# First layer normalisation with its centring split, and the third stage's weight products moved beside it

### What is the reference?

```python
def _L1_conv_ref(x, ...):              # second layer
    ...
    wy = _conv1x1(y, W_w, W_b)
    mean = wy.mean(axis=(0, 2, 3), keepdims=True)
    var = wy.var(axis=(0, 2, 3), keepdims=True)
    wy = (wy - mean) * jax.lax.rsqrt(var + 1e-05)
    wy = wy * bn_gamma[None, :, None, None] + bn_beta[None, :, None, None]
    return wy + x

def _L2_attn_ref(x, w_qkv, w_proj, b_proj):   # third layer, x is _ln_t(t)
    B, N, C, H = (4, 1024, 128, 8)
    qkv = (x @ w_qkv).reshape(b, n, 3, H, c)
    ...
    attn = jnp.einsum('bhqc,bhkc->bhqk', q, k) * SCALE
    ...
    out = jnp.einsum('bhqk,bhkc->bhqc', attn, v)
    return out @ w_proj + b_proj

def _ln_t(v, eps=1e-05):
    m = jnp.mean(v, axis=-1, keepdims=True)
    s = jnp.var(v, axis=-1, keepdims=True)
    return (v - m) / jnp.sqrt(s + eps)
```

### What was edited?

The foldings leave the first stage. One is made ahead of the second stage's last weighting, one behind it, the other two within the first normalisation. PE's twenty idle products at the end of the second stage, and those in the first normalisation, go.

The first normalisation no longer centres `XO`. With C for the centring matrix and the batch normalisation's scale s and shift h per channel, C(X + s WY + h) is summed in PSUM as C X, before the barrier of the second stage, and (C s) WY behind it, with `centre_s` as the scaled matrix; C h is one column, added where PSUM is read. The batch statistics are aggregated behind the barrier. The pixel order of the third stage is made where `XN` is written. `XO` itself is made by GpSimd.

The first half's inverse deviation is taken as soon as its variance is there, and the first two products of the third stage, which read the first half alone, are issued ahead of the barrier between the normalisation and that stage.

The core of the diff:

```diff
-        FOLD_AT = (11, 26)
+        MASKS_AT = 11
+        FOLDS = (0, 2, 1, 3)
+        DEV0, VAR0 = 2, 6
...
-                    if b >= 2:
-                        pe.wait_ge(w3l_ready, 2)
...
-                    if n in FOLD_AT:
-                        fold(FOLD_AT.index(n))
...
+            def fold(n):
+
+                piece = FOLDS[n]
+                k, j = divmod(piece, 2)
+                for h in range(4):
+                    head = 4 * j + h
+                    right = wqkvT[:, 1, head, :] if k == 0 else wproj[:, head, :]
+                    mm = pe.matmul(ps[:, n % 2, h * P:(h + 1) * P], wqkvT[:, 2 * k, head, :], right, start=True, stop=True)
+                mm.then_inc(w3_mm, 1)
...
+                    if u == NT:
+                        wait_loaded(pe, 2)
+                        pe.wait_ge(f_exp, 4 * (NT - 1))
+                        fold(0)
...
-                idle(20, 0)
+                fold(1)
+                pe.wait_ge(f_exp, 4 * NT)
+                pe.wait_ge(centre_ready, 1)
+                for i, x in enumerate(BOTH):
+                    pe.matmul(ps[:, DEV0 + i, :], centre[:], X[:, x], start=True, stop=False)
...
+            def first_norm(k):
+
+                tiles = TT // P
+                pe.wait_ge(w3l_ready, 1)
+                fold(2)
+                pe.wait_ge(centre_ready, 2)
+                for i in range(2):
+                    for part in range(2):
+                        mm = pe.matmul(ps[:, DEV0 + i, part * 2 * P:(part + 1) * 2 * P], centre_s[:], WY[:, 0, part, i, :],
+                                       start=False, stop=(part == 1))
+                        if i == 0 and part == 0:
+                            pe.wait_ge(bn_ready, 1)
+                            pe.matmul(ps[:, 4, 0:1], centre[:], bshift[:], start=True, stop=True).then_inc(shift_mm, 1)
+                    mm.then_inc(mean_mm, 1)
+                for i in range(2):
+                    pe.wait_ge(sq_done, i + 1)
+                    for m in range(tiles):
+                        mm = pe.matmul(ps[:, VAR0 + i, m:m + 1], sq[:, i, m * P:(m + 1) * P], avg[:, 0:1], start=True, stop=True)
+                    mm.then_inc(var_mm, 1)
+                for i in range(2):
+                    pe.wait_ge(rstd_ready, i + 1)
+                    for m in range(tiles):
+                        mm = pe.matmul(ps[:, 4 + i, m * P:(m + 1) * P], rstd[:, i, m:m + 1].broadcast_to([P, P]), ident[:],
+                                       start=True, stop=True)
+                    mm.then_inc(rb_mm, 1)
+                pe.wait_ge(w3l_ready, 2)
+                fold(3)
+                pe.wait_ge(xl_done, 1)
+                for n in range(EARLY_MADE):
+                    make(n)
...
+                for n in range(EARLY_MADE, made):
                     make(n)
+                pe.wait_ge(w3l_ready, 4)
...
+                    if n == NT + 1:
+                        low_fold(0)
...
                 link(ins)
+                end_stage(dve, k)
                 dve.bn_aggr(bmv[:], bst[:].rearrange("p t s -> p (t s)")).then_inc(bmv_ready, 1)
                 dve.wait_ge(bstd_ready, 1)
                 link(dve.reciprocal(bscale[:], bstd[:]))
                 link(dve.tensor_tensor(bscale[:], bscale[:], bng[:, 0:1], ALU.mult))
+                dve.tensor_scalar(centre_s[:], centre[:], bscale[:], None, ALU.mult).then_inc(centre_ready, 1)
                 link(dve.tensor_tensor(bshift[:], bmv[:, 0:1], bscale[:], ALU.mult))
                 dve.tensor_tensor(bshift[:], bng[:, 1:2], bshift[:], ALU.subtract).then_inc(bn_ready, 1)
 
-                for i in range(NB):
-                    dve.wait_ge(bn_out, i * P // TT + 1)
-                    x = slice(i * P, (i + 1) * P)
-                    hf, part, at = i // 4, i // 2 % 2, slice(i % 2 * P, (i % 2 + 1) * P)
-                    blocks = "p (j x y) -> p j x y"
-                    dve.tensor_tensor(XO[:, x].rearrange("p (y j x) -> p j x y", y=BS, x=BS),
-                                            X[:, x].rearrange(blocks, y=BS, x=BS),
-                                            WY[:, 0, part, hf, at].rearrange(blocks, y=BS, x=BS), ALU.add)
-                end_stage(dve, k)
+                dve.wait_ge(shift_mm, 1)
+                dve.tensor_copy(cshift[:], ps[:, 4, 0:1]).then_inc(bn_ready, 1)
+                low_fold(1)
+
+            def low_fold(n):
+
+                dve.wait_ge(w3h_ready, n + 1)
+                low(dve, w3l[:, FOLDS[n], :], ps[:, n % 2, :], w3h[:, FOLDS[n], :]).then_inc(w3l_ready, 1)
...
-                    dve.tensor_copy(dev[:, i, :], ps[:, i, :])
+                    if c == 0:
+                        dve.tensor_scalar(dev[:, i, :], ps[:, DEV0 + i, :], cshift[:], None, ALU.add)
+                    else:
+                        dve.tensor_copy(dev[:, i, :], ps[:, i, :])
+                    if c == 0 and i == 0:
+                        dve.wait_ge(std_done, 1)
+                        dve.reciprocal(rstd[:, 0, :], nstd[:, 0, :]).then_inc(rstd_ready, 1)
...
+                            blocks = "p (i x y) -> p i x y"
+                            dve.tensor_tensor(dst[:, x].rearrange("p (i y x) -> p i x y", y=BS, x=P // BS),
+                                              dev[:, i, :].rearrange(blocks, y=BS, x=P // BS),
+                                              ps[:, 4 + i, :].rearrange(blocks, y=BS, x=P // BS), ALU.mult).then_inc(xn_done, 1)
...
+                low_fold(2)
+                low_fold(3)
...
+            def high_fold(n):
+
+                act.wait_ge(w3_mm, n + 1)
+                act.activation(w3h[:, FOLDS[n], :], ps[:, n % 2, :], ACT.Copy).then_inc(w3h_ready, 1)
...
+                    if n == NT:
+                        high_fold(0)
...
+                early_sqrt()
+                end_stage(act, k)
                 act.wait_ge(bmv_ready, 1)
                 act.activation(bstd[:], bmv[:, 1:2], ACT.Sqrt, bias=eps5[:]).then_inc(bstd_ready, 1)
-                act.wait_ge(bn_ready, 1)
-                for hf in range(2):
-                    wy = WY[:, 0, :, hf, :]
-                    act.activation(wy, wy, ACT.Identity, bias=bshift[:], scale=bscale[:]).then_inc(bn_out, 1)
-                end_stage(act, k)
+                high_fold(1)
+                high_fold(2)
...
+                        act.wait_ge(bn_ready, 2)
+                        act.activation(sq[:, i, :], ps[:, DEV0 + i, :], ACT.Square, bias=cshift[:]).then_inc(sq_done, 1)
...
+                        high_fold(3)
...
+                end_stage(pool, k, low_taps)
...
+                pool.wait_ge(bn_ready, 1)
+                for hf in range(2):
+                    for part in range(2):
+                        at = hf * TT + part * 2 * P
+                        ins = pool.tensor_scalar(XO[:, at:at + 2 * P].rearrange("p (a y x) -> p a x y", y=BS, x=P // BS),
+                                                 WY[:, 0, part, hf, :].rearrange("p (a x y) -> p a x y", y=BS, x=P // BS),
+                                                 bscale[:], bshift[:], ALU.mult, ALU.add)
+                link(ins)
+                whole = XO[:].rearrange("p (i y x) -> p i x y", y=BS, x=P // BS)
+                pool.tensor_tensor(whole, whole, X[:, 0:N].rearrange("p (i x y) -> p i x y", y=BS, x=P // BS), ALU.add)
```

More of the change, by code:

```diff
@@ L211, in build @@
         bshift = sb("bshift", [P, 1], where=sB)
+        cshift = sb("cshift", [P, 1], where=sB)
+        centre_s = sb("centre_s", [P, P], where=sB)
         sB.close()
@@ L390, in build @@
         p1_out = [sem("p1_out0"), sem("p1_out1")]
-        wy_mm, wy_out, bmv_ready, bstd_ready, bn_ready, bn_out = (sem(n) for n in (
-            "wy_mm", "wy_out", "bmv_ready", "bstd_ready", "bn_ready", "bn_out"))
+        wy_mm, wy_out, bmv_ready, bstd_ready, bn_ready, shift_mm = (sem(n) for n in (
+            "wy_mm", "wy_out", "bmv_ready", "bstd_ready", "bn_ready", "shift_mm"))
         mean_mm, sq_done, var_mm, std_done, xn_done, xh_done = (sem(n) for n in (
@@ L502, in build @@
         FIRST_MADE = [("q", 0, 7), ("v", (0, 0), 6), ("v", (1, 0), 5), ("v", (2, 0), 4)]
+        EARLY_MADE = 2
         MADE = FIRST_MADE + [piece for s in range(TILES) for piece in made_at(s)]
@@ L669, in project @@
                     mm.then_inc(pj0_mm, 1)
[L671 to L680, removed]
                 def scores(n):
@@ L735, in theta @@
                     elif b == 1:
-                        pe.wait_ge(w3l_ready, 4)
+                        pe.wait_ge(pj0_out, PIECES * B)
                     else:
@@ L862, in stage2, with make @@
                         transposes(u)
-                idle(20, 0)
+                fold(1)
[3 more added lines that the diff above has]
+                    pe.matmul(ps[:, DEV0 + i, :], centre[:], X[:, x], start=True, stop=False)
+                end_stage(pe, k)
+            def make(n):
+                kind, what, bank = MADE[n]
+                wait(pe, pc_low, made_before(n))
```

(52 more changed lines are left out.)

### Where does the old version spend its time?

One profiled execution on the slowest core, in us unless ns is written; L12 is line 12 of the kernel. 1 busy time (PEld: TensorE's weight loads), 2 busy tenths in 40 slices (PEclk: granted clock), 3 DMA queues, 4 the chain that ended last, 5 costly groups with the idle time before them and its releaser, 6 DMA issues.

```text
span 567.7 us, 11584 instructions; the slowest of 8 cores (558.8 to 567.7 us)
## 1 busy us (share of the span) xinstructions
PE 527.8 (93%) x4462; PEld 406.3 (72%) x4462; DVE 374.8 (66%) x707; ACT 344.6 (61%) x681; POOL 209.7 (37%) x229
## 2 busy tenths in 40 slices
PE   2789999999999978999999999999999999898897
PEld 2577887787754536788899888886754697675685
DVE  3686756656666544777777666763657489628985
ACT  3366665665555764777676566655656584328785
POOL 3454445444324650232332222335010349006933
PEclk9999999999999998999999999999989999959999
DMA  8932222211200000000000000100550000000300
GB/s 206 298 116 58 58 60 73 62 59 58 62 1 10 2 1 0 1 0 3 1 1 2 1 1 1 47 30 1 148 171 0 1 2 0 2 1 24 125 1 19
DMA packets 12286, 24.23 MB, mean 43 GB/s; under 512 B 4304, under 2 KB 5928, under 8 KB 11848
## 3 DMA queue, kind: packets, MB, share of 16 engines
q1 hardware_dynamic: 12232, 23.49, 13.9%
HBM read 22.95 MB, written 0.28 MB: 41 GB/s over the span
## 4 chain that ended last, share of the span: by engine, by line
PE 75%; DVE 10%; ACT 5%; issue 4%; POOL 2%; PEldq 1%; DMA 1%; PEld 1%; SPq 1%; DVEq 0%; POOLq 0%; ACTq 0%
PE ps L314 11%; PE ps L315 10%; PE ps L316 10%; PE ps L958 6%; PE ps L714 5%; PE ps L691 5%; DVE moe_hl L310 4%; PE ps L726 3%; PE ps L702 3%; PE ps L877 2%; PE ps L660 1%; PEldq L439 1%; PE ps L888 1%; PE ps L819 1%; DMA wmaskf<-in_wmask 1%
## 5 line engine op out<-in xcount | busy, mean ns | idle before, releaser
L2275 POOL TENSOR_SCALAR prob<-prob,rsum 128x128 f32<-128x128 f32 (+3 forms) x64 | 47.8, 747 | 128.4 <-DVE rsum L1536 128.4
L310 DVE TENSOR_TENSOR pTl<-ps,pTh 128x512 fp32r<-128x512 f32 (+2 forms) x96 | 50.3, 551 | 46.2 <-ACT pTh L2038 45.9
L1877 ACT ACTIVATE uT<-ps,gshift,grstd 128x1024 f32<-128x1024 f32 (+1 forms) x32 | 36.9, 1152 | 47.3 <-PE ps L714 47.2
L2206 POOL TENSOR_TENSOR prob<-prob,sum 128x512 f32<-128x512 f32 x32 | 34.3, 1072 | 73.9 <-DVE sum L1389 73.9
L2038 ACT ACTIVATE pTh<-ps 128x512 fp32r<-128x512 f32 (+2 forms) x96 | 43.7, 490 | 24.8 <-PE ps L958 24.4
L2029 ACT ACTIVATE prob<-ps,nmax 128x128 f32<-128x128 f32 (+3 forms) x64 | 47.6, 744 | 8.3 <-DVE nmax L1530 8.1
L310 DVE TENSOR_TENSOR moe_hl<-moe_h,moe_hh 128x512 fp32r<-128x512 f32 x48 | 47.8, 1021 | 7.1 <-ACT moe_hh L2110 5.5
L1371 DVE TENSOR_REDUCE max<-ps 128x8 f32<-128x512 f32 x32 | 22.0, 688 | 43.5 <-PE ps L691 43.4
L1530 DVE TENSOR_REDUCE nmax<-ps 128x1 f32<-128x128 f32 (+3 forms) x64 | 47.9, 748 | 0.2 <-PE ps L948 0.2
L958 PE MATMUL ps<-ident,prob 128*128 128x128 f32 x288 | 43.2, 277 | 0.9 <-POOL prob L2275 0.8
L691 PEld LDWEIGHTS ps<-k,qm 64*64 64x64 f32 x1024 | 32.7, 136 | 10.9 <-issue 10.9
(11 more groups left out here) (337 smaller groups left out, 1378.6 us busy)
## 6 DMA issues: line engine op xcount, KB each, us to landing
xwin<-in_xwin SPq DMA_DIRECT2D x32, 256.0 KB, 2.7
moe_w<-in_moe_w SPq DMA_DIRECT2D x2, 2048.0 KB, 13.3
X<-in_x SPq DMA_DIRECT2D x4, 512.0 KB, 9.1
moe_cb<-rows SPq DMA_DIRECT2D x4, 512.0 KB, 6.1
wqkvT<-in_wqkv SPq DMA_DIRECT2D x1, 1536.0 KB, 13.0
moe_w<-in_moe_w SPq DMA_DIRECT2D x2, 512.0 KB
taps<-in_taps SPq DMA_DIRECT2D x1, 928.0 KB
wmaskf<-in_wmask SPq DMA_DIRECT2D x1, 768.0 KB
```

The lines of the kernel that those rows point to most:

```text
L310: return eng.tensor_tensor(dst, whole, high.bitcast(F32), ALU.subtract)
L1877: act.activation(dst.rearrange("p h s q -> p s h q"), src.rearrange("p u (m h q) -> p (u m) h q", h=H0, q=QB), ACT.Identity, bias=gshift[: ...
L2275: pool.tensor_scalar(pr, pr, rsum2[:, s % 4:s % 4 + 1], 1.0, ALU.mult, ALU.mult).then_inc(nm_done, 1)
```

### What were the times without the change?

| what | value |
|---|---|
| time, median of 3 runs | 568.18 us (from 567.74) |
| the profiled execution's own time | 569.47 us |
| its span, slowest core (core 5) | 567.7 us |
| spans of the 8 cores | 558.8 to 567.7 us |
| PE / PEld busy | 93% / 72% of the span |
| DVE / ACT / POOL busy | 66% / 61% / 37% |
| granted TensorE clock, mean | 0.975 of full speed |

### What happened to the run time?

New time over old: 0.9882, so faster.

| | before | after |
|---|---|---|
| median time | 568.5 us | 562.2 us |
| profiled execution: time / slowest core's span | 569.47 / 567.7 us | 560.01 / 558.2 us |
| spans of the 8 cores | 558.8 to 567.7 us | 552.0 to 558.2 us |
| first stage, first to last transpose, median of 8 cores | 137.05 us | 132.9 us |
| joint, median of 8 cores | 18.6 us (20.3 on two) | 16.6 us (on all) |

The ratio of the times is 0.9882, with a 95% interval of 0.9861 to 0.9904: 6.7 us less, between 5.5 and 7.9. The medians are over all executions, the ratio leaves out those in which a whole die ran at a lower clock. Both stretches are read off all 8 traced cores of a kernel.

What follows compares the result with a forecast made beforehand. PE was taken to bound the first stage around the foldings, and waits to bound the joint. 568.2 - 3.8 - 2.8 = 561.6 us, with 0.4 us allowed for the unseen: 562.0 us, between 558.5 and 566.0.

Steps and rivals of the forecast that it cites:

- The first stage: Around both foldings PE is always busy; taking two foldings out gives 2 x 1.8 us plus 0.2 us knock-on, 3.8 us.
- Places for the foldings: From second into third stage: two foldings fit into PE's waits; one behind the last weighting costs 0.95 us.
- Statistics held back by the barrier: End of second stage: folding and centring of X move the barrier to near 210.9, holding batch statistics back some 1.9 us.
- The joint: Last weighting to third stage: centring 2.0 us for 3.16, first product 3.7 us earlier; 2.8 us reaches the end.
- What DVE then owed: Start of third stage: low parts of two foldings, about 1.4 us, ahead of the first pieces' own, partly hidden.
- The rest of the normalisation counted as before: After the first square, near 213.9: all as before but for the first half alone, first product near 220.5.
- Two products issued ahead of the barrier: Start of third stage: first product, counted for the first half alone, near 220.5, 3.7 us earlier.
- The way to a slower kernel: Joint into third stage: clock stays low without idle products, GpSimd and DVE slow each other; 10 us, 571.5 us; slower 0.03.
- The other part: Within the slower case: GpSimd and DVE slow each other on the new strided forms; no size of its own.

### Why was the prediction right, and where its sum was off?

The forecast was 562.0 us, between 558.5 and 566.0, and the time is 562.2 us. The main cause is the one it put first: the foldings stood in a stage in which PE is never idle, and in the second stage and the first normalisation they stand, nearly all, where PE waited. The first stage shrank from 137.05 to 132.9 us (median of the 8 traced cores), 4.1 us, and nothing grew for it: the stretch from that stage to the second's last weighting kept its 44.8 us. The rest is the joint between that last weighting and the third stage's first score, 18.6 us before and 16.6 after on cores whose clock held. Together 6.1 us, and the measured gain is 6.4 us by the medians and 6.7 us by the ratio. PE is the matmul engine, DVE VectorE and ACT ScalarE.

- **The first stage, forecast 3.8 us.** Measured 4.1 us. With the foldings alone moved the first stage took 133.6 us (median; 132.3 to 135.2), 3.5 us less than before.
- **Places for the foldings: two free in PE's waits, one paid for behind the weighting.** Right in the main. With the four foldings moved alone the joint stayed at 18.6 us where the clock held. The one behind the last weighting stands ahead of the barrier, forecast at 0.95 us; with the foldings back in the first stage that barrier came 0.4 us earlier and no more, as ACT then came to it last, by its table load. With the third one moved from PE's wait to a later place the joint was 16.7 us on cores whose clock held, against 16.6.
- **Statistics held back by the barrier, forecast 1.9 us.** Too much: the root of the variance started 5.1 us behind the start of the last weighting in place of 4.0, 1.1 us later.
- **The joint, forecast 2.8 us less up to the third stage's first score.** This is the step that was mis-sized. The forecast let the centring fall from the 3.16 us of the page of before to 2.0 us, and counted the difference as a gain of the change. That page shows one of the two cores of eight whose granted clock fell just there (0.67 over 213 to 218 us), at 3.16 us for 1.98; its joint was 20.3 us, and six others had 18.6. On the typical core the joint gave 2.0 us, on the page's two 3.7. The forecast lies between. It had the first product of the third stage 3.7 us earlier; against the start of the last weighting it came 4.6 us earlier than on the page's core and 3.0 us earlier than on a core whose clock held. What DVE then owed was sized right, 0.9 us. So a gain of clock of 1.2 us that six cores of eight did not have stood against a barrier that held the statistics 0.8 us less than forecast: that the total came out within 0.2 us is in part luck.
- **The rest of the normalisation counted as before.** It had a new cost: `XN`, written in another order of pixels, took 1.07 us for each half in place of 0.69. Some 0.4 to 0.5 us of it is chain, by an estimate from the rows after, since the second half waits for PE in any case.
- **Two products issued ahead of the barrier between the normalisation and the third stage.** The forecast expected the joint to gain by PE's earlier start less what DVE owed. With no early products at all the joint was 16.6 us too, and the time 561.7 us. The early start brought nothing. With one of the two low parts of the foldings that DVE owes behind that barrier made earlier the joint was 16.2 us: DVE and PE stand within half a microsecond of each other there.
- **The way to a slower kernel: a clock that falls when the idle products go.** It didn't come, but a part of it is real, at the joint. In the change one folding fills PE's wait for the scaled centring matrix; in the 24 core traces of the three kernels that have it there the clock never fell at the joint. With that one folding moved behind the wait, PE had 1.7 us idle there on all eight cores, the clock fell on 3 of them, their joint took 21.2 us, and the kernel 566.2 us. In the four kernels that leave that wait empty the clock fell on 14 of 32 cores; in the four that fill it, on none of 32. The forecast had counted two foldings as fitting into PE's waits and nothing more; one of them also keeps some 3 to 4 us from being lost. The other part, GpSimd and DVE slowing each other, did not show: the second half of `XN`, with GpSimd done, took as long as the first.

The two parts are not worth the same. With the foldings alone moved the time went from 568.9 to 565.9 us. The split of the centring alone gave no time, 569.9 us, though its joint is 2.8 us shorter where the clock held (15.8 to 18.6): its slowest core ran at a mean granted clock of 0.963 against 0.971, and with eight idle products in the empty wait, which make no result, it took 567.6 us. Its one traced execution has no core below 0.972, so where the 0.963 of others was lost stays open; by the medians of 8 cores the first stage took 137.8 us with the split alone and 138.5 with the idle products, 137.05 before. Filling the wait gave back 2.4 us, of which the joint itself explains up to 1.5 (17.3 to 15.8 us on three cores).

In the kernel with the emptied wait the granted clock of one core was 0.50 over the 6 us from 213 to 219, with PE busy in all of them, and 0.90 over the next 6. The Trainium skill, TensorE: Matmul & The Clock Gate, Part 1, says that the throttled clock is the default state and that activity releases it. The trace agrees in so far as the clock fell behind a wait of PE and came back under work; it also shows 6 us of full work at the lower clock. The same part of the Trainium skill's page also says that the gate runs by its own phase, so that one kernel meets it differently from run to run. That fits what was seen between cores: behind the wait ahead of the centring 2, 6, 3 and 3 of the 8 cores of one execution lost the clock in the four kernels that leave it empty. No run here shows the phase itself.

### What carries over to other kernels?

Work off the path belongs where the bounding engine already waits, and the place is chosen twice: once so that it adds nothing, and once so that it keeps the matmul engine busy in a wait that would cost it the clock. Read the granted clock of every core before a duration of the page goes into a sum, since the slowest core's page can show the row at its worst. Behind a barrier ask which engine owes the first result; an early start of another one is worth nothing there.

### What did the runs show that I had not expected?

- A wait of PE of 1.7 to 2.2 us ahead of the first centring products could lose half the clock behind it, on 2, 6, 3 and 3 of 8 cores in four kernels. It did not have to: the other cores had the same wait, and one of 1.7 us ahead of the third stage's first product cost no clock on any of 8 cores. The price was 1.5 to 1.7 us of joint in three kernels and 4.5 us with the folding moved out of the wait, where the lower clock lasted through the variance and the spreading too; why it lasted longer there is open.
- Between cores of one execution the late stages, from the first expert product to the last, took 150.6 to 158.7 us over all traces, the same instructions in each. The slowest core, which sets the time, stood 7 to 12 us above the median span of the cores with a mean granted clock of 0.993, by the medians of each kernel.
- A 128x512 VectorE product written in blocks of another order took 1.07 us against 0.69 us written straight, with GpSimd at work beside it or not.
